# The tile tables of a graph layer, built by sums over partitions on TensorE in place of a loop on VectorE

## The chip, the cores and the metric

The kernel runs on one core of one Trainium2 chip. The metric is the device time of one execution in microseconds (us), the median of three runs. Of the core's engines the text speaks of TensorE (PE in the profile, its weight loads PEld), VectorE (DVE), ScalarE (ACT), GpSimd (POOL) and SyncE, which here only issues transfers (SP).

## What is computed

A graph layer and a layer of routed experts, on 3125 nodes of 256 values and 53125 edges. Cut to what matters here:

```
# x: (3125, 256), src, dst: (53125,), edge_attr: (53125, 256); dst is sorted
h = layernorm(x)
for every edge e, with heads = src and tails = dst:
    message_fwd[e]  = [h[src], edge, h[src] + edge, h[src] * edge] @ W_fwd.T  + b_fwd     # goes to node dst[e]
    message_back[e] = [h[dst], edge, h[dst] + edge, h[dst] * edge] @ W_back.T + b_back    # goes to node src[e]
agg = mean of the messages at each node
x = x + layernorm(leaky_relu(agg) + h) * gamma + beta
x = x + one expert of 32 for each node, chosen by the largest router logit, applied to layernorm(x)
```

The kernel sums the rows ahead of the weights: for each node it adds up h, edge and h * edge over its edges, 769 numbers with the count, and multiplies by the weights afterwards.

## The kernel before

Nodes lie in 25 blocks of 128 (NBLK). Edges are grouped by the block of their node, once by dst (TO in the code) and once by src (FROM), and each group is padded to whole tiles of 128 edges, with at most 440 tiles (TILES) to a direction.

**The setup** (the first 217 us) counts the edges of each block, ranks them, normalises x, sums and transposes the weights, and fills tables in DRAM. VectorE runs most of it, one step behind the other: the helper `done` gives each instruction a semaphore and waits for it before the next. GpSimd clears parts of one large SBUF tensor, the arena, beside it: L426 after the ranks, L428 when the normalised rows have been stored, L432 when VectorE has signalled `slots_ready` at L763. SyncE issues the transfers in the order of its program: after the edge table (L285) it issues two transfers that fill the experts' row table in DRAM with ones (L289), and then waits for `tables_done`, `wt_read` and `flag_ready` (L291 to L294) before it loads the first edge tiles (L309, L313).

**The tile tables** are the part that changes, L766 to L805, all on VectorE. For each of the 440 tile numbers they hold: the block of the tile in each direction (`tile_blk_i`), the first node of its block (`first_n`), and the place of its first edge (`first_e`, `tile_rows_i`). `tend` has, in each partition alike, the number of tiles up to the end of each block, so that the block of tile t is the count of blocks b with t >= tend[b]. A loop of 24 rounds (L776 to L788) adds one comparison at a time, on a tile of 128 x 440 where every partition holds the same numbers:

```
v.scalar_tensor_tensor(tbv[:, :, FROM], tile_n, tend[:, bass.ds(b + FROM * NBLK, 1)], tbv[:, :, FROM], ALU.is_ge, ALU.add)
v.tensor_scalar(step_t, tile_n, tend[:, bass.ds(b + TO * NBLK, 1)], sm(9, NBLK - 1)[:, bass.ds(b, 1)], ALU.is_ge, ALU.mult)
v.scalar_tensor_tensor(tbv[:, :, TO], tile_n, tend[:, bass.ds(b + TO * NBLK, 1)], tbv[:, :, TO], ALU.is_ge, ALU.add)
v.tensor_tensor(delta_t, delta_t, step_t, ALU.add)
```

They are L779, L783, L785 and L788. Ahead of the loop stand two clears (L767, L768) and four steps of 25 columns (L770 to L773); behind it L791 to L805 turn the sums into the tables, and L806 signals `flag_ready`. TensorE waits for it (L1063) before it transposes the weights (L1072), ScalarE copies these out (L522, `wt_read`), GpSimd passes it on as `tables_done` (L445), and SyncE starts the first loads. VectorE clears two more parts of the arena meanwhile (L809, L812).

**The first pass** (to about 1340 us) takes 440 tiles by dst: load, a gather of rows by GpSimd (L449), a one-hot matrix by ScalarE, a product by VectorE (L838), two products on TensorE (L1084, L1085), an addition into the arena (L853), and a scatter of each tile to the order by src by GpSimd (L458). For each pair of tiles VectorE also makes the scatter's addresses (L826, L829, L832). **The second pass** takes the 440 tiles by src. Then come the layer's dense part and the experts.

Of the kernel before, what the change touches and what calls it, by code (L numbers as in the profile page):

```python
# [5 lines left out]
ALU = mybir.AluOpType  # L6
ACT = mybir.ActivationFunctionType
AX = mybir.AxisListType

P = 128  # L10
# [3 lines left out]
NBLK = (N + P - 1) // P  # L14
# [5 lines left out]
TILES = -(-((E + NBLK * (P - 1)) // P) // UNROLL) * UNROLL  # L20
# [16 lines left out]
TO, FROM = 0, 1  # L37


def gnn_ffn(nc, x, src, dst, edge, w_fwd, b_fwd, w_back, b_back, gamma, beta,  # L40
# [4 lines left out]
    with ctx:  # L45
        def sb(name, cols, dt=F32, rows=P):
            return ctx.enter_context(nc.sbuf_tensor(name, [rows, cols], dt))

        def sem(name):
            return ctx.enter_context(nc.semaphore(name))  # L50
# [15 lines left out]
        def carve(cols, dt=F32):  # L66
            words = cols if dt in (F32, I32) else (cols + 1) // 2
            assert at[0] + words <= NBLK * SB
            a = at[0]
            at[0] = a + words  # L70
            assert at[0] <= NBLK * SB
            v = arena[:, a:a + words]
            return v if dt == F32 else v.bitcast(dt)
# [15 lines left out]
        empty = carve(SENT)  # L89
        EDGES_END = at[0]  # L90
        tile_n = carve(TILES)
        tile_b = carve(2 * TILES)
        step_t = carve(TILES)
        delta_t = carve(TILES)
        rows_f = carve(2 * TILES)
        sorted_f = carve(4)
        TILES_END = at[0]
# [21 lines left out]
        first_n = sb("first_n", TILES)  # L119
        iota_f = sb("iota_f", P)  # L120
        ident = sb("ident", P)
        before = sb("before", P)
        ones_m = sb("ones_m", P)
        small = sb("small", 18 * 2 * NBLK + 1)
        tile_blk_i = sb("tile_blk_i", 2 * TILES, I32, 1)
# [9 lines left out]
        def sm(i, cols=2 * NBLK, dt=F32):  # L135
            v = small[:, i * 2 * NBLK:i * 2 * NBLK + cols]
            return v if dt == F32 else v.bitcast(dt)
# [31 lines left out]
        ps = [ctx.enter_context(nc.psum_tensor(f"ps{i}", [P, 1024], F32)) for i in range(4)]  # L169
# [19 lines left out]
        zeroed = sem("zeroed")  # L189
        to_out, tables_done, u_step = sem("to_out"), sem("tables_done"), sem("u_step")  # L190
        disorder_ready, disorder_sum = sem("disorder_ready"), sem("disorder_sum")
        tb_done, td_done, te_done = sem("tb_done"), sem("td_done"), sem("te_done")
        flag_ready = sem("flag_ready")
        wsum_ready, wt_ready, wt_read = sem("wsum_ready"), sem("wt_ready"), sem("wt_read")
        meta_in = [sem(f"meta_in{u}") for u in range(UNROLL)]
# [40 lines left out]
        tot_ps = [ps[d][:, 0:NBLK] for d in range(2)]  # L236
        base_ps = [ps[d][:, 512:512 + NBLK] for d in range(2)]
        dis_ps = ps[2][:, 512:513]

# [8 lines left out]
        def _(sp):  # L250
# [46 lines left out]
            def load_tiles(k, with_edges):  # L297
                assert 2 * UNROLL == 16
                k16 = 16 * k if isinstance(k, int) else sp.snap(16 * k)
                for h in range(0, UNROLL, 4):  # L300
                    _, row = nc.values_load_multi_w_load_instructions(
                        tile_rows_i[0:1, bass.ds(k16 + 2 * h, 8)], engines=[mybir.EngineType.SP],
                        min_val=0, max_val=SLOTS + E - P,
                        skip_runtime_bounds_check_because="clamped to the tables when computed")
                    for u in range(h, h + 4):
                        sp.wait_ge(mm_done, k * UNROLL + u + 1)
                        if not isinstance(k, int):
                            sp.wait_ge(sent[u], k16)
                        sp.dma_start(Xi[:, u, 2 * D:], to_dram[bass.ds(row[2 * (u - h) + 1], P), :]).then_inc(meta_in[u], 16)  # L309
                        if with_edges:  # L310
                            e0 = nc.s_assert_within(row[2 * (u - h)], 0, E - P, skip_runtime_bounds_check_because="clamped "
                                                    "to the edges when computed")
                            sp.dma_start(Xv[:, u, D:2 * D], edge[bass.ds(e0, P), :]).then_inc(edges_in[u], 16)  # L313
# [301 lines left out]
        def _(v):  # L615
            steps = [0]

            def done(ins):

                steps[0] += 1  # L620
                ins.then_inc(v_step, 1)
                v.wait_ge(v_step, steps[0])
# [11 lines left out]
            tile_f, tend, off = sm(7), sm(14), sm(15)  # L634
# [128 lines left out]
            v.nop().then_inc(slots_ready, 1)  # L763


            tbv = tile_b.rearrange("p (d t) -> p t d", d=2)  # L766
            done(v.memset(tile_b, 0.0))  # L767
            done(v.memset(delta_t, 0.0))  # L768

            done(v.tensor_tensor_scan(sm(8, NBLK), ones_m[:, 0:NBLK], tot_ps[TO], 0.0, ALU.mult, ALU.add))  # L770
            done(v.tensor_tensor(sm(8, NBLK), sm(8, NBLK), tot_ps[TO], ALU.subtract))
            done(v.tensor_tensor(sm(8, NBLK), sm(8, NBLK), tile_f[:, TO * NBLK:(TO + 1) * NBLK], ALU.subtract))
            done(v.tensor_tensor(sm(9, NBLK - 1), sm(8, NBLK)[:, 1:NBLK], sm(8, NBLK)[:, 0:NBLK - 1], ALU.subtract))  # L773
            v.nop().then_inc(tb_done, 1)
            v.nop().then_inc(td_done, 1)
            with v.Fori(1, NBLK) as b1_:  # L776
                b = b1_ - 1
                v.wait_ge(tb_done, b1_)
                v.scalar_tensor_tensor(tbv[:, :, FROM], tile_n, tend[:, bass.ds(b + FROM * NBLK, 1)],  # L779
                                       tbv[:, :, FROM], ALU.is_ge, ALU.add)  # L780
                v.wait_ge(td_done, b1_)

                v.tensor_scalar(step_t, tile_n, tend[:, bass.ds(b + TO * NBLK, 1)], sm(9, NBLK - 1)[:, bass.ds(b, 1)],  # L783
                                ALU.is_ge, ALU.mult).then_inc(te_done, 1)
                v.scalar_tensor_tensor(tbv[:, :, TO], tile_n, tend[:, bass.ds(b + TO * NBLK, 1)],  # L785
                                       tbv[:, :, TO], ALU.is_ge, ALU.add).then_inc(tb_done, 1)
                v.wait_ge(te_done, b1_)
                v.tensor_tensor(delta_t, delta_t, step_t, ALU.add).then_inc(td_done, 1)  # L788
            v.wait_ge(tb_done, NBLK)
            v.wait_ge(td_done, NBLK)  # L790
            done(v.tensor_copy(tile_blk_i[:, :], tile_b[0:1, :]))  # L791
            done(v.tensor_scalar(first_n[:, :], tbv[:, :, TO], float(P), None, ALU.mult))

            done(v.tensor_scalar(step_t, tile_n, float(P), -1.0, ALU.mult, ALU.add))
            done(v.tensor_scalar(delta_t, delta_t, sm(8, NBLK)[:, 0:1], None, ALU.add))
            done(v.tensor_tensor(delta_t, delta_t, step_t, ALU.add))
            done(v.tensor_scalar(first_e[:, :], delta_t, in_order, None, ALU.mult))
            rf = rows_f.rearrange("p (t f) -> p t f", f=2)
            done(v.tensor_scalar(rf[:, :, 0], delta_t, float(E - P), None, ALU.min))
# [41 lines left out]
            def sums_of(d, k, last):  # L841
                _, blocks = nc.values_load_multi_w_load_instructions(
                    tile_blk_i[0:1, bass.ds(k * UNROLL, UNROLL)], engines=[mybir.EngineType.DVE],
                    min_val=0, max_val=NBLK - 1,
                    skip_runtime_bounds_check_because="a count of at most NBLK - 1 comparisons that hold")
                for u in range(UNROLL):
                    if not last or u + AHEAD < UNROLL:
                        product(d, k, u + AHEAD)
                    sums = arena[:, bass.ds(blocks[u] * SB + d * SW, SW)]
                    n = k * UNROLL + u  # L850
                    v.wait_ge(mm_done, n + UNROLL + 1)
                    v.wait_ge(summed, n + RING)
                    v.tensor_tensor(sums, sums, ps[u % RING][:, 0:SW], ALU.add).then_inc(summed, 1)  # L853
# [189 lines left out]
        def _(pe):  # L1043
# [10 lines left out]
            for d in (FROM, TO):  # L1054
# [3 lines left out]
                                 start=True, stop=True).then_inc(base_ready, 1)  # L1058
            pe.wait_ge(disorder_ready, 1)
            nc.tensor.matmul(dis_ps, ones_m[0:RP, :], sorted_f[0:RP, 0:1], start=True, stop=True).then_inc(disorder_sum, 1)  # L1060

            pe.wait_ge(wsum_ready, 2)
            pe.wait_ge(flag_ready, 1)  # L1063
            ws = w_raw.rearrange("p (d o i) -> p d o i", d=2, o=2)
            for i in range(6):
                if i >= 3:
                    pe.wait_ge(wt_read, i - 2)
                for j in range(2):
                    d, kk = (2 * i + j) // 6, (2 * i + j) % 6
# [7 lines left out]
            with pe.Fori(0, 2 * GROUPS) as k:  # L1077
                for u in range(UNROLL):
# [7 lines left out]
                                     stop=True).then_inc(mm_done, 1)  # L1086
# [61 lines left out]
            for i in range(2):  # L1148
                nc.tensor.matmul(ps[0][:, i * 512:i * 512 + half], before[:, :], M[:, i * half:(i + 1) * half],
                                 start=True, stop=True)  # L1150
                last = nc.tensor.matmul(ps[1][:, i * 512:i * 512 + half], ones_m[:, :], M[:, i * half:(i + 1) * half],
                                        start=True, stop=True)
# [71 lines left out]
```

## Time and profile before

| | us |
|---|---|
| three runs | 2445.01, 2448.12, 2453.02 |
| median | 2448.12 |
| profiled execution, first to last instruction (its span, the one time that the profile has of it) | 2438.5 |
| of it: setup, to the first load of an edge tile | 216.65 |
| VectorE busy in the whole span | 1635.6 (67%) |
| TensorE busy | 1676.3 (69%) |
| GpSimd busy | 1432.7 (59%) |

The profile names a group of instructions by engine, line of the kernel, and the tiles written and read. A timeline row has the start, the duration, the engine and line, and in brackets how long the engine had been idle before and what ended that. A window row has the busy time of each engine in a stretch with the number of instructions that begin in it, then the granted TensorE clock (1.00 is all of it), the share of the 16 transfer engines' time that was used, and GB/s.

### The profile page before, as it was taken

The page shows a single profiled execution, that of the slowest core. Times are in us where ns is not written, and L with a number is a line of the kernel's source. Part 1 is how long each engine was busy: PE and PEld are TensorE (multiplying, and loading weights), DVE is VectorE, ACT ScalarE, POOL GpSimd, SP SyncE. Part 2 cuts the span into 40 slices and gives each one's busy share as a digit, 9 for nine tenths or more (in the row PEclk, how much of TensorE's full clock was granted, in tenths as well). Part 3 has the DMA queues.
Part 4 walks back from the last instruction along what each step waited for, and adds up shares of the span by engine and source line. Part 5 has one row for each costly group of instructions (what it writes and reads, how often), then busy time and mean ns, then how long its engine had stood idle before and what let it go on. Part 6 is the DMA issues. An engine that isn't in the chain of part 4 may idle for free.

```text
span 2438.5 us, 39981 instructions
## 1 busy us (share of the span) xinstructions
PE 1676.3 (69%) x5230; PEld 1005.0 (41%) x5231; DVE 1635.6 (67%) x3448; ACT 1126.6 (46%) x3350; POOL 1432.7 (59%) x1446
## 2 busy tenths in 40 slices
PE   0002666666666666666666799999999888852991
PEld 0001333333333333333333455555555477742881
DVE  8897555555555555555555799999999857761222
ACT  0003666666666666666666455555555433320210
POOL 4333777777777777777777677777777500004003
PEclk9998888888888888888889999999999999975655
DMA  5242555555555555555555466666666611402334
GB/s 191 85 147 74 149 153 151 154 152 152 153 149 154 153 152 152 153 151 153 155 152 143 141 205 199 200 205 201 204 199 204 153 45 33 92 16 79 103 95 123
DMA packets 322972, 349.05 MB, mean 143 GB/s; under 512 B 112687, under 2 KB 279183, under 8 KB 322701
## 3 DMA queue, kind: packets, MB, share of 16 engines
q1 hardware_dynamic: 248746, 164.85, 24.9%
q0 software_dynamic: 66144, 176.68, 23.7%
q10 hardware_dynamic: 8064, 7.34, 0.9%
q14 instruction: 14, 0.11, 0.0%
q8 instruction: 4, 0.07, 0.0%
HBM read 260.25 MB, written 91.71 MB: 144 GB/s over the span
## 4 chain that ended last, share of the span: by engine, by line
PE 30%; issue 24%; POOL 22%; DVE 11%; DMA 10%; DVEq 1%; POOLq 1%; SPq 1%; ACT 0%; ACTq 0%
PE ps L1084 15%; POOL X L449 12%; POOL rows_by_src L458 9%; PE ps L1085 7%; DMA rows_by_src<-X,slot_to 4%; DMA X<-to_table 2%; PE ps L1179 2%; DMA X<-h_rows,X 1%; PE ps L1192 1%; PE ps L1176 1%; PE ps L1105 1%; POOL rows_by_expert L497 1%; PE ps L1163 1%; DVE arena L643 1%; DMA X<-outputs_by_expert,rows 1%
## 5 line engine op out<-in xcount | busy, mean ns | idle before, releaser
L1084 PE MATMUL ps<-X,PROH 128*128 128x512 f32 x1760 | 1021.0, 664 | 409.6 <-DVE PROH L838 408.7
L449 POOL DMA_INDIRECT X<-h_rows,X x880 | 844.7, 960 | 365.8 <-issue 217.2
L853 DVE TENSOR_TENSOR arena<-arena,ps 128x769 f32 x880 | 835.6, 950 | 30.9 <-PE ps L1085 29.6
L838 DVE TENSOR_TENSOR PROH<-X 128x256 f32<-128x256 f32 x880 | 377.9, 429 | 434.1 <-DMA X<-h_rows,X 323.9
L530 ACT ACTIVATE PROH<-dist,ones_m 128x128 f32<-128x128 f32 x880 | 353.4, 402 | 608.4 <-PE ps L1085 575.8
L1084 PEld LDWEIGHTS ps<-X,PROH 128*128 128x128 f32 x1760 | 345.6, 209 | 547.6 <-DVE PROH L838 500.8
L1085 PE MATMUL ps<-PROH 128*128 128x257 f32 x1760 | 562.2, 403 | 0.0
L1085 PEld LDWEIGHTS ps<-PROH 128*128 128x128 f32 x1760 | 361.0, 205 | 479.7 <-issue 479.7
L458 POOL DMA_INDIRECT rows_by_src<-X,slot_to x440 | 445.5, 1013 | 134.1 <-issue 132.6
L527 ACT ACTIVATE dist<-iota_f,key_blk 128x128 f32<-128x128 f32 x440 | 176.6, 401 | 14.3
L527 ACT ACTIVATE dist<-iota_f,X 128x128 f32<-128x128 f32 x440 | 170.6, 388 | 14.1 <-DMA X<-rows_by_src 14.0
L545 ACT ACTIVATE key_blk<-key_dst,first_n 128x1 f32<-128x1 f32 x440 | 129.6, 295 | 53.9
L1105 PE MATMUL ps<-w_gnn,X 128*128 128x256 f32 x600 | 140.0, 383 | 0.0
L542 ACT ACTIVATE key_dst<-late,X 128x1 f32<-128x1 f32 x440 | 129.6, 295 | 14.4
L491 POOL TENSOR_TENSOR arena<-arena,X 128x256 f32 x25 | 18.5, 738 | 190.8 <-DMA arena<-in_x_dram 190.8
L539 ACT ACTIVATE late<-X,first_e 128x1 f32<-128x1 int32 x440 | 123.8, 281 | 12.8 <-DMA X<-to_table 6.4
L507 POOL DMA_INDIRECT X<-outputs_by_expert,rows x25 | 24.3, 971 | 173.0 <-DMA outputs_by_expert<-X 159.6
L1105 PEld LDWEIGHTS ps<-w_gnn,X 128*128 128x128 f32 x600 | 110.2, 190 | 13.5 <-DVE X L898 0.5
L1056 PE MATMUL ps<-small,ones_m 125*128 125x25 f32 x4 | 1.2, 392 | 129.8 <-DVE arena L707 129.8
L1025 DVE COPY X<-ps 64x128 f32<-64x128 f32 x56 | 12.9, 283 | 112.4 <-PE ps L1187 112.4
L1163 PE MATMUL ps<-ident,X 128*128 128x128 f32 x112 | 27.1, 421 | 52.8 <-DMA X<-rows_by_expert 52.8
L424 POOL TENSOR_TENSOR arena<-arena 125x425 f32<-125x425 f32 x25 | 37.5, 1501 | 41.5 <-DVE arena L650 39.9
(185 smaller groups left out, 1144.5 us busy)
## 6 DMA issues: line engine op xcount, KB each, us to landing
X<-rows_by_src SPq DMA_DIRECT2D x440, 129.0 KB
X<-in_edge_attr_dram SPq DMA_DIRECT2D x440, 128.0 KB
X<-h_rows,X POOLq DMA_INDIRECT x880, 3.1
rows_by_expert<-ones_m SPq DMA_DIRECT2D x2, 3584.0 KB, 31.9
X<-rows_by_expert SPq DMA_DIRECT2D x56, 128.0 KB, 2.3
outputs_by_expert<-X ACTq DMA_DIRECT2D x56, 128.0 KB, 1.7
X<-to_table SPq DMA_DIRECT2D x440, 3.0 KB
rows_by_src<-X,slot_to POOLq DMA_INDIRECT x440, 2.8
```

What stands on the lines that cost most here:

```text
L449: g.indirect_dma_start(out=Xv[:, u, at_:at_ + D], out_offset=None, in_=table_rows[:, :], in_offset=bass.IndirectOffsetOnAxis(ap=Xi[:, u, 2 ...
L458: g.indirect_dma_start(out=from_dram[:, :], out_offset=bass.IndirectOffsetOnAxis(ap=slot_to[:, u:u + 1], axis=0), in_=Xv[:, u, D:D + SENT] ...
L527: a.activation(dist[:, (u % 2) * P:(u % 2 + 1) * P], iota_f[:, :], ACT.Square, bias=key).then_inc(dist_ready, 1)
L530: a.activation(OHv[:, u % RING, :], dist[:, (u % 2) * P:(u % 2 + 1) * P], ACT.Relu, scale=-1.0, bias=ones_m[:, 0:1]).then_inc(oh_ready, 1)
L539: a.activation(late[:, w:w + 1], Xi[:, u, 2 * D + EDGE:2 * D + EDGE + 1], ACT.Relu, scale=-1.0, bias=first_e[:, bass.ds(n, 1)]).then_inc(l ...
L542: a.activation(key_dst[:, w:w + 1], late[:, w:w + 1], ACT.Identity, scale=4096.0, bias=Xv[:, u, 2 * D + NDST:2 * D + NDST + 1]).then_inc(k ...
L545: a.activation(key_blk[:, u:u + 1], key_dst[:, w:w + 1], ACT.Identity, bias=first_n[:, bass.ds(n, 1)]).then_inc(key_done, 1)
L838: v.tensor_tensor(PRv[:, u % RING, 0:D], Xv[:, u, 0:D], Xv[:, u, D:2 * D], ALU.mult).then_inc(prod_ready, 1)
L853: v.tensor_tensor(sums, sums, ps[u % RING][:, 0:SW], ALU.add).then_inc(summed, 1)
L1084: nc.tensor.matmul(acc[:, 0:512], OHv[:, u % RING, :], Xv[:, u, 0:2 * D], start=True, stop=True)
L1085: nc.tensor.matmul(acc[:, 512:SW], OHv[:, u % RING, :], PRv[:, u % RING, :], start=True, stop=True).then_inc(mm_done, 1)
L1105: last = nc.tensor.matmul(ps[2][:, 0:D], ST[:, d, kk, :], w_gnn[:, (d * 6 + kk) * D:(d * 6 + kk + 1) * D], start=(d == 0 and kk == 0), sto ...
```

## The change

The loop, its two clears and its semaphores go. Partition b of a tile of 24 partitions takes over block b: three products with the identity matrix put `tend` of both directions and the step of the edge numbers into the diagonal, one sum over columns brings them to one number per partition (`at_part`), and one comparison for each direction gives a tile of 24 x 440 zeros and ones (`past`). TensorE sums these over the partitions: a product with ones for each direction (the block numbers) and one with `jump` (24 x 128, the steps) for the edge numbers, all 128 rows of the result alike. VectorE then reads the three results from PSUM. The two additions behind the loop (L795, L796) become one instruction. The tables in the arena grow from 3084 to 3291 columns, so that the clear at L809 takes 207 columns more and that at L426 as many less.

```diff
--- before.py
+++ after.py
@@ -89,9 +89,12 @@
         empty = carve(SENT)
         EDGES_END = at[0]
         tile_n = carve(TILES)
-        tile_b = carve(2 * TILES)
         step_t = carve(TILES)
         delta_t = carve(TILES)
+        past = carve(2 * TILES)
+        at_part = carve(4)
+        jump = carve(P)
+        own = carve(3 * NBLK)
         rows_f = carve(2 * TILES)
         sorted_f = carve(4)
         TILES_END = at[0]
@@ -189,7 +192,7 @@
         zeroed = sem("zeroed")
         to_out, tables_done, u_step = sem("to_out"), sem("tables_done"), sem("u_step")
         disorder_ready, disorder_sum = sem("disorder_ready"), sem("disorder_sum")
-        tb_done, td_done, te_done = sem("tb_done"), sem("td_done"), sem("te_done")
+        past_ready, tiles_summed = sem("past_ready"), sem("tiles_summed")
         flag_ready = sem("flag_ready")
         wsum_ready, wt_ready, wt_read = sem("wsum_ready"), sem("wt_ready"), sem("wt_read")
         meta_in = [sem(f"meta_in{u}") for u in range(UNROLL)]
@@ -236,6 +239,8 @@
         tot_ps = [ps[d][:, 0:NBLK] for d in range(2)]
         base_ps = [ps[d][:, 512:512 + NBLK] for d in range(2)]
         dis_ps = ps[2][:, 512:513]
+        blk_ps = [ps[3][:, 512:512 + TILES], ps[3][:, 0:TILES]]
+        delta_ps = ps[2][:, 0:TILES]
 
 
 
@@ -763,37 +768,30 @@
             v.nop().then_inc(slots_ready, 1)
 
 
-            tbv = tile_b.rearrange("p (d t) -> p t d", d=2)
-            done(v.memset(tile_b, 0.0))
-            done(v.memset(delta_t, 0.0))
-
             done(v.tensor_tensor_scan(sm(8, NBLK), ones_m[:, 0:NBLK], tot_ps[TO], 0.0, ALU.mult, ALU.add))
             done(v.tensor_tensor(sm(8, NBLK), sm(8, NBLK), tot_ps[TO], ALU.subtract))
             done(v.tensor_tensor(sm(8, NBLK), sm(8, NBLK), tile_f[:, TO * NBLK:(TO + 1) * NBLK], ALU.subtract))
             done(v.tensor_tensor(sm(9, NBLK - 1), sm(8, NBLK)[:, 1:NBLK], sm(8, NBLK)[:, 0:NBLK - 1], ALU.subtract))
-            v.nop().then_inc(tb_done, 1)
-            v.nop().then_inc(td_done, 1)
-            with v.Fori(1, NBLK) as b1_:
-                b = b1_ - 1
-                v.wait_ge(tb_done, b1_)
-                v.scalar_tensor_tensor(tbv[:, :, FROM], tile_n, tend[:, bass.ds(b + FROM * NBLK, 1)],
-                                       tbv[:, :, FROM], ALU.is_ge, ALU.add)
-                v.wait_ge(td_done, b1_)
-
-                v.tensor_scalar(step_t, tile_n, tend[:, bass.ds(b + TO * NBLK, 1)], sm(9, NBLK - 1)[:, bass.ds(b, 1)],
-                                ALU.is_ge, ALU.mult).then_inc(te_done, 1)
-                v.scalar_tensor_tensor(tbv[:, :, TO], tile_n, tend[:, bass.ds(b + TO * NBLK, 1)],
-                                       tbv[:, :, TO], ALU.is_ge, ALU.add).then_inc(tb_done, 1)
-                v.wait_ge(te_done, b1_)
-                v.tensor_tensor(delta_t, delta_t, step_t, ALU.add).then_inc(td_done, 1)
-            v.wait_ge(tb_done, NBLK)
-            v.wait_ge(td_done, NBLK)
-            done(v.tensor_copy(tile_blk_i[:, :], tile_b[0:1, :]))
-            done(v.tensor_scalar(first_n[:, :], tbv[:, :, TO], float(P), None, ALU.mult))
+
+            B = NBLK - 1
+            diag = ident[0:B, 0:B]
+            done(v.tensor_tensor(own[0:B, 0:B], tend[0:B, TO * NBLK:TO * NBLK + B], diag, ALU.mult))
+            done(v.tensor_tensor(own[0:B, B:2 * B], tend[0:B, FROM * NBLK:FROM * NBLK + B], diag, ALU.mult))
+            done(v.tensor_tensor(own[0:B, 2 * B:3 * B], sm(9, B)[0:B, :], diag, ALU.mult))
+            done(v.tensor_reduce(at_part[0:B, 0:3], own[0:B, 0:3 * B].rearrange("p (f b) -> p f b", f=3), AX.X, ALU.add))
+            for d in (TO, FROM):
+                done(v.tensor_scalar(past[0:B, d * TILES:(d + 1) * TILES], tile_n[0:B, :], at_part[0:B, d:d + 1], None,
+                                     ALU.is_ge))
+            done(v.tensor_scalar(jump[0:B, :], ones_m[0:B, :], at_part[0:B, 2:3], None, ALU.mult))
+            v.nop().then_inc(past_ready, 1)
+
+            v.wait_ge(tiles_summed, 1)
+            done(v.tensor_copy(tile_blk_i[:, TO * TILES:(TO + 1) * TILES], blk_ps[TO][0:1, :]))
+            done(v.tensor_copy(tile_blk_i[:, FROM * TILES:(FROM + 1) * TILES], blk_ps[FROM][0:1, :]))
+            done(v.tensor_scalar(first_n[:, :], blk_ps[TO], float(P), None, ALU.mult))
 
             done(v.tensor_scalar(step_t, tile_n, float(P), -1.0, ALU.mult, ALU.add))
-            done(v.tensor_scalar(delta_t, delta_t, sm(8, NBLK)[:, 0:1], None, ALU.add))
-            done(v.tensor_tensor(delta_t, delta_t, step_t, ALU.add))
+            done(v.scalar_tensor_tensor(delta_t, delta_ps, sm(8, NBLK)[:, 0:1], step_t, ALU.add, ALU.add))
             done(v.tensor_scalar(first_e[:, :], delta_t, in_order, None, ALU.mult))
             rf = rows_f.rearrange("p (t f) -> p t f", f=2)
             done(v.tensor_scalar(rf[:, :, 0], delta_t, float(E - P), None, ALU.min))
@@ -1058,6 +1056,13 @@
                                  start=True, stop=True).then_inc(base_ready, 1)
             pe.wait_ge(disorder_ready, 1)
             nc.tensor.matmul(dis_ps, ones_m[0:RP, :], sorted_f[0:RP, 0:1], start=True, stop=True).then_inc(disorder_sum, 1)
+
+            pe.wait_ge(past_ready, 1)
+            B = NBLK - 1
+            for d in (TO, FROM):
+                nc.tensor.matmul(blk_ps[d], ones_m[0:B, :], past[0:B, d * TILES:(d + 1) * TILES], start=True, stop=True)
+            nc.tensor.matmul(delta_ps, jump[0:B, :], past[0:B, TO * TILES:(TO + 1) * TILES],
+                             start=True, stop=True).then_inc(tiles_summed, 1)
 
             pe.wait_ge(wsum_ready, 2)
             pe.wait_ge(flag_ready, 1)
```

## Rows read from the trace of the kernel before

**Rows 1.** Windows of the setup; the columns are told under the table above

```profile
154.00:204.00 50.00, 0.00 (x0) 0.00 (x0) 49.89 (x95) 0.00 (x0) 0.00 (x0) 1.00 0.29 87
173.00:216.60 43.60, 4.32 (x24) 4.11 (x24) 41.60 (x72) 3.37 (x6) 0.00 (x0) 1.00 0.00 0
```

**Rows 2.** Timeline of VectorE and GpSimd, 141 to 154 us

```profile
141.08 12.26 POOL L432 MEMSET arena<- 128x14587 f32 x1 [6.93 <-DVEq L763]
...
141.32 0.79 DVE L767 MEMSET arena<- 128x880 f32 x1 [1.85 <-issue]
...
142.73 0.21 DVE L770 TENSOR_TENSOR_SCAN small<-ones_m,ps 128x25 f32<-128x25 f32 x1
...
143.41 0.18 DVE L773 TENSOR_TENSOR small<-small 128x24 f32<-128x24 f32 x1
...
145.08 8.50 DVE L783 TENSOR_SCALAR arena<-arena,small 128x440 f32<-128x440 f32 x1
```

**Rows 3.** Groups by line, 140 to 217 us: count, busy us, mean ns, idle before

```profile
L783 DVE TENSOR_SCALAR arena<-arena,small 128x440 f32<-128x440 f32 x24 | 19.9, 828 | 0.0
L779 DVE SCALAR_TENSOR_TENSOR arena<-arena,small 128x440 f32<-128x440 f32 x24 | 15.9, 664 | 0.9 <-DVEq L774 0.9
```

**Rows 4.** Timeline from the end of the loop to the first load

```profile
203.65 0.61 DVE L791 CAST tile_blk_i<-arena 1x880 int32<-1x880 f32 x1
...
204.72 0.39 DVE L794 TENSOR_SCALAR arena<-arena 128x440 f32<-128x440 f32 x1
205.14 0.45 DVE L795 TENSOR_SCALAR arena<-arena,small 128x440 f32<-128x440 f32 x1
205.63 0.62 DVE L796 TENSOR_TENSOR arena<-arena 128x440 f32<-128x440 f32 x1
206.28 0.45 DVE L797 TENSOR_SCALAR first_e<-arena 128x440 f32<-128x440 f32 x1
...
214.15 2.54 DVE L812 MEMSET arena<- 128x2975 f32 x1 [0.69 <-DVE arena L809]
...
216.65 0.38 SPq L309 DMA_DIRECT2D X<-to_table  x1
```

**Rows 5.** Timeline of GpSimd and VectorE at 88 us

```profile
88.59 4.27 POOL L426 MEMSET arena<- 128x5004 f32 x1
88.68 4.57 DVE L737 CAST arena<-arena 125x425 int32<-125x425 f32 x1 [5.31 <-POOL arena L424]
```

**Rows 6.** Timeline of VectorE and TensorE: comparable instructions elsewhere in the kernel

```profile
137.87 0.60 DVE L745 TENSOR_REDUCE arena<-arena 125x1 f32<-125x425 f32 x1
...
227.62 1.02 PE L1084 MATMUL ps<-X,PROH 128*128 128x512 f32 x2
228.48 0.60 PE L1085 MATMUL ps<-PROH 128*128 128x257 f32 x2
...
2179.62 0.26 DVE L967 TENSOR_SCALAR w_gnn<-w_gnn,rows 128x32 f32<-128x32 f32 x1
...
2179.99 1.70 PE L1149 MATMUL ps<-w_gnn,before 128*128 128x400 f32 x2 [2.82 <-DVEq L968]
...
2185.73 0.58 DVE L974 COPY w_gnn<-ps 128x400 f32<-128x400 f32 x1 [5.85 <-PE ps L1151]
```

**Rows 7.** Window inside the products of L1149 and L1151

```profile
2182.00:2184.00 2.00, 2.00 (x4) 1.01 (x3) 0.00 (x0) 0.00 (x0) 0.00 (x0) 0.50 0.00 0
```

**Rows 8.** Line L898 by itself: duration min, median, max in ns, first and last start

```profile
L898 DVE SCALAR_TENSOR_TENSOR X<-X,arena,ps x25: 471/481/482, 1966.9 to 2161.7; 128x256 f32<-128x256 f32 x25
```

**Rows 9.** Issue of the fill of the experts' row table, on SyncE

```profile
135.59 23.67 SPq L289 DMA_DIRECT2D rows_by_expert<-ones_m  x2
```

**Rows 10.** Windows at the end of that fill

```profile
160.00:172.00 12.00, 0.00 (x0) 0.00 (x0) 12.00 (x23) 0.00 (x0) 0.00 (x0) 1.00 1.00 298
172.50:173.00 0.50, 0.00 (x0) 0.00 (x0) 0.50 (x2) 0.00 (x0) 0.00 (x0) 1.00 0.20 56
```

**Rows 11.** Line L458 by itself, first pass: duration min, median, max in ns

```profile
L458 POOL DMA_INDIRECT rows_by_src<-X,slot_to x440: 978/1016/1269, 224.4 to 1355.7; - x147
```

## The prediction

> **What bounds the kernel now.** I read three views in this order. First the windows of the setup: between 154 and 204 us VectorE is busy for 49.89 of 50 us and no other engine starts anything, and from 173 us to the first load of an edge tile the transfers stand still too (share 0.00) [rows 1]. So in that stretch one engine sets the time, and what is taken from it comes off the start of everything behind it. Second the timeline just before and after the loop, which gives the two anchors of the sum: L770 starts at 142.73 us [rows 2] and L797, the first step of the tables that the change leaves alone, at 206.28 us [rows 4]. The change has to be priced between these two. Third the same timeline for what else runs there: GpSimd's clear of the arena (L432), from 141.08 for 12.26 us, to 153.34 [rows 2]. The first L783 begins at 145.08 and takes 8.50 us, to 153.58, where the other 23 take (19.9 - 8.5) / 23 = 0.50 us each [rows 2, 3]. It ended 0.24 us after the clear: a tensor_scalar of this form did not get through while GpSimd's clear was writing. The short steps L770 and L773, in the middle of the same clear, took their usual 0.2 us [rows 2], and L779, a scalar_tensor_tensor, has a mean of 664 ns with its first one in the clear, too. So 8 us of the loop's time are not the loop's: they belong to the clear, and removing the loop doesn't remove them if the new code issues such an instruction in the same place. It does (the comparison).
>
> **The change, part by part.** (1) The clears L767 and L768 go: L770 moves from 142.73 to 141.32, where L767 stood, 1.41 us earlier; L773 then ends at 142.18 instead of 143.59 [rows 2].
>
> (2) Added on VectorE, each with its wait. Three masks of 24 x 24, each like L773, 0.18 and some 0.03 to the next [rows 2]: to 142.86. A sum over 72 columns: L745 took 0.60 for 425 columns [rows 6], a step of 24 takes 0.18, so 0.23 by a line between them, and it ends at about 143.1. If masks and sum can't pass beside the clear either, they come after it and cost 0.9 us more; if they can, nothing.
>
> (3) The first comparison (tensor_scalar, 440 columns, one scalar per partition) is issued at 143.1 and waits for L432: I let it end at 153.58, as L783 did. Unknown is whether 24 partitions instead of 128 change that; the other end is 0.49 us after its issue, at 143.6, and it is a rival below. Second comparison: 0.49 from L795 to L796 [rows 4], to 154.07. `jump`: L967 took 0.26 for 32 columns, L795 0.45 for 440 [rows 6, 4], so 0.30 for 128 and 0.04 of wait: 154.41. The signal takes 0.11, as from L967's end to the first product of L1149 [rows 6]: TensorE starts at 154.5.
>
> (4) Three fp32 products of 440 columns on TensorE, a wait that is new to VectorE, with everything left of the tables queued behind it. Nearest row: L1149 and L1151 are four products of 400 columns, from 2179.99 to the copy L974 at 2185.73 [rows 6], 5.74 us at a granted clock of 0.50, the 1.2 GHz level [rows 7]. Scaled to three of 440: 5.74 x 3/4 x 1.1 = 4.74 us, hand-over included. The other end is the 2.4 GHz level: the product of 512 columns at 227.62 is followed by the next line's 0.86 us later [rows 6], so three of 440 would take 2.2 us, 2.6 with the hand-over. I take 4.74, since TensorE comes out of idle time here as it does ahead of L1149, 2.82 us there [rows 6]: VectorE goes on at 159.24. The Trainium skill ("TensorE: Matmul & The Clock Gate", section "Wait — 56ns, not 53.3ns?") gives N / 1.2 GHz from start to start of cold matmuls, an estimated 0.37 us for 440 columns and 1.1 us for the three, which would make the gain 47.5 us. The trace does not agree for fp32: four products of 400 columns in 5.74 us are 1.4 us apiece, four times that.
>
> On TensorE itself the 24 transposes of the weights queue behind the new wait. They wait for `flag_ready` anyway, which comes later from the same VectorE chain: nothing.
>
> (5) Three reads of PSUM by VectorE take the place of L791 (0.61) and L792. L974 took 0.58 for 400 columns [rows 6], so 0.62 and 0.04 of wait for 440: 1.98 for three, to 161.22. `step_t` as before, 0.42 from L794 to L795 [rows 4]: 161.64. One instruction instead of L795 and L796, with an operand in PSUM: L898 takes 481 ns for 256 columns [rows 8], plus 184 at about 1.05 ns is 0.67, with the wait 0.71: L797 starts at 162.35 instead of 206.28. That is 43.93 us, with the loop's 24 rounds, its registers and semaphores all inside the two anchors.
>
> (6) The arena: L812 clears 2975 columns in 2.54 us [rows 4], 0.85 ns each. L809 gets 207 more, 0.18 us, hidden: SyncE's first load starts at 216.65 without waiting for VectorE's clears, and L812 ended at 216.69; VectorE is next needed when the tile has arrived. L426 gets 207 less: 5004 in 4.27 us, and the cast L737 behind it, of the kind that doesn't pass, was held for 4.57 us, to the clear's end [rows 5]. So the path gains 0.18 us.
>
> Sum: 43.93 + 0.18 = 44.1 us. From L797 to the first load nothing changes (10.37 us [rows 4]). Against the profiled execution this is a span of 2438.5 - 44.1 = 2394.4; the median of the runs, 2448.12, lies 9.6 above that span with the launch around it, and I carry that over: 2404.0 us.
>
> **What is late next.** The fill of the experts' rows (L289), issued at 135.59 [rows 9], keeps the transfers fully busy from 160 to 172 us and is nearly done in the half microsecond to 173 [rows 10]. Its cover was the loop: the first load came 44 us after it. Now that load is issued at 216.65 - 44.1 = 172.55, on the same queue, right behind the fill's end. I cost this at 0 to 0.5 us and take 0. But it is a stop: a table stage that ends still earlier only brings the load into the fill, so that all my uncertainties in the direction of a larger gain are worth about half a microsecond.
>
> **Rivals.** A, the forecast above: 2404. B, the comparison isn't held by the clear, because it touches 24 partitions. Then TensorE starts at 144.4, the PSUM reads end at 151.1, `step_t` (a tensor_scalar) is held in its place to 153.58, and L797 starts at 154.3, 52 us early. The fill lets only about 44.6 of them through: 2403.5. Against it: L783, L737 and the clear [rows 2, 5] show a hold for the whole rest of the clear, not a slower pace. The Trainium skill ("SBUF — State Buffer", section "Who interferes with whom") says that issue order, not an operation's shape, decides who blocks; no row here shows it for 24 partitions. C, the start of the tile loop meets the fill: loads, and code that the engines fetch for the loop, come late by 2 to 8 us, since transfers that stood idle [rows 1] are now full at that point [rows 10]: 2406 to 2412. For it: the coincidence is within half a microsecond; against it: the fill ends whatever else happens. D, no change: something else ends at about 216 us. In the trace nothing runs that could, with transfers at 0 and every engine but VectorE idle [rows 1]; I leave it as a remainder at 2448. E, slower: the first pass takes another rhythm. GpSimd's scatter L458 takes 1016 ns at the median and up to 1269 [rows 11]; the address step L829, a tensor_scalar, runs once for each pair of tiles beside it. If the new start set the two so that each of these 220 steps held one scatter for the longest time, that costs 220 x 0.253 = 55.7 us, and the time is 2404.0 + 55.7 = 2460, 12 us slower than before; from 174 held scatters on the gain is gone. Against it: every tile is brought into step by semaphores, not by the start, and with the median at 1016 few are held now.
>
> **The numbers.** A 0.72, B 0.07, C 0.15, D 0.03, E 0.03. The likeliest is A, 2404. The runs before spread from 3.1 below to 4.9 us above their median, and a new median may do as much; with the half microsecond of the fill below, and above the 0.9 of (2) and most of C, the range is 2397 to 2413. A difference under 0.3% (7 us) can't be told from no change in this kernel; A, B and C are all faster by more: 0.94, within 0.3% 0.03, slower 0.03.
>
> **What would show it.** Right: in the changed profile the first comparison takes about 10 us and ends within 0.3 us of L432's end; the three products span 4 to 5 us; L797's successor starts near 162.2 us, the first load near 172.5, and the later stages have their old lengths. Wrong step by step: a comparison of 0.5 us (B); products that take 3 us or less (the clock); a gap between the first load and the first gather that is longer than before (C). The forecast falls if the first load comes later than about 180 us, or if the first pass is longer than before by more than a few us.

## The result, and the profile after

The changed kernel takes 2405.23 us in the median of four runs (2403.32 to 2406.13), the kernel before 2449.56 beside it. The ratio is 0.9823, with a 95% interval of 0.9809 to 0.9838: 40 to 47 us less, 43 or 44 in the middle. The forecast was 2404.0, in a range of 2397 to 2413. The profiled execution has a span of 2401.5 us and took 2403.32 as a run, so the launch around a span is 1.8 us, not the 9.6 that the prediction carried over.

The timeline of the changed kernel, from GpSimd's clear to the first gather; L783 are the two comparisons (the row shows the first alone), L795 answers to L797 of [rows 4], L1077 to the transposes L1072, L314 to the first load L309:

```profile
140.93 12.25 POOL L437 MEMSET arena<- 128x14587 f32 x1 [6.95 <-DVEq L768]
140.96 0.21 DVE L771 TENSOR_TENSOR_SCAN small<-ones_m,ps 128x25 f32<-128x25 f32 x1 [1.66 <-issue]
...
142.48 0.22 DVE L781 TENSOR_REDUCE arena<-arena 24x3 f32<-24x72 f32 x1
142.73 10.69 DVE L783 TENSOR_SCALAR arena<-arena 24x440 f32<-24x440 f32 x1
...
154.31 3.29 PE L1063 MATMUL ps<-arena,ones_m 24*128 24x440 f32 x4 [15.38 <-DVEq L786]
...
157.41 1.67 PE L1064 MATMUL ps<-arena 24*128 24x440 f32 x2
...
159.11 0.60 DVE L789 CAST tile_blk_i<-ps 1x440 int32<-1x440 f32 x1 [4.91 <-PE ps L1064]
...
...
161.46 0.68 DVE L794 SCALAR_TENSOR_TENSOR arena<-ps,small,arena 128x440 f32<-128x440 f32 x1
162.17 0.45 DVE L795 TENSOR_SCALAR first_e<-arena 128x440 f32<-128x440 f32 x1
...
166.11 5.35 PE L1077 MATMUL ps<-ident,X 128*128 128x128 f32 x24 [7.03 <-DVEq L804]
...
171.50 0.60 ACT L527 ACTIVATE w_gnn<-ps 128x512 f32<-128x512 f32 x1 [0.26 <-PE ps L1077]
...
174.39 0.38 SPq L314 DMA_DIRECT2D X<-to_table  x1
...
176.91 1.14 POOL L454 DMA_INDIRECT X<-h_rows,X  x1 [23.72 <-DMA X<-to_table]
```

The short steps end at 142.70, and the first comparison then takes 10.69 us, to 153.42, where GpSimd's clear ended at 153.18: the picture of [rows 2], with 24 partitions in place of 128. TensorE starts at 154.31, its last product ends at 159.08. L795 starts at 162.17, where L797 stood at 206.28 [rows 4]: 44.11 us earlier. Up to here the trace follows the sum to some tenths at each step, and to a tenth in the whole. The first load is at 174.39 instead of 216.65, only 42.26 us earlier, and the first gather at 176.91, also 42.26 (it was at 219.17 before). So 1.85 us were lost between L795 and the first load, a stretch that the prediction had left unchanged. SyncE waits there for two things, the copies of the weights and GpSimd's signal `tables_done`, and both came later. The 24 transposes take 5.35 us instead of 4.32, and ScalarE's last copy of the weights ends at 172.10, 9.93 us after L795's start; before, it was 8.99 (206.28 to 215.27). But SyncE doesn't start its 1.3 us of preparation at 172.10: it waits 1.0 us more, for the signal of L450, as the last row of its waits says (L320 is the instruction behind them; us in total, times, longest):

```profile
SPq L320 <- POOLq L450: 1.0, 1, 1.0
```

In the kernel before, the signal came 2.1 us ahead of the last copy (213.2 against 215.27); now it comes behind it. So the signal alone sets the first load, and the later copies cost nothing beside it.

Line views of GpSimd's queue show why it is late: the load of the flag into a register, the branch over the code for unsorted edges, the signal (minimum, median and maximum in ns, then first and last start in us). First the kernel before, then the changed one:

```profile
L437 POOLq TENSOR_LOAD <-flag_i x1: 491/491/491, 210.2 to 210.2; - x1
L439 POOLq COMPARE_BRANCH  x1: 50/50/50, 210.7 to 210.7; - x1
L445 POOLq EVENT_SEMAPHORE  x1: 17/17/17, 213.2 to 213.2; - x1
```

```profile
L442 POOLq TENSOR_LOAD <-flag_i x1: 1207/1207/1207, 166.1 to 166.1; - x1
L444 POOLq COMPARE_BRANCH  x1: 50/50/50, 167.3 to 167.3; - x1
L450 POOLq EVENT_SEMAPHORE  x1: 17/17/17, 173.1 to 173.1; - x1
```

The load of the flag takes 1207 ns instead of 491, and from the branch to the signal go 5.8 us instead of 2.5. Windows of the changed kernel in this stretch (the columns as in [rows 1]: the last three are the granted clock, the transfers' share and GB/s):

```profile
160.00:172.00 12.00, 5.35 (x24) 4.98 (x24) 8.36 (x12) 3.49 (x6) 0.00 (x0) 1.00 1.00 297
172.00:172.50 0.50, 0.00 (x0) 0.00 (x0) 0.00 (x0) 0.09 (x1) 0.00 (x0) 1.00 0.50 146
```

In the kernel before, the transfers stood still while GpSimd did this [rows 1]; now they are full to 172 us and still at 0.50 in the half microsecond behind it, the end of the fill [rows 9, 10].

### The profile page after: what moved, and what is told of

Its sections match the earlier page's. It is cut to its first block, busy times and chain, and to the rows that moved or that the text cites. A ratio compares the mean times of both kernels' runs of the same rounds, so it can differ in the third digit from the quotient of the medians.

```text
span 2401.5 us, 39779 instructions
## 1 busy us (share of the span) xinstructions
PE 1680.9 (70%) x5236; PEld 1006.5 (42%) x5237; DVE 1585.9 (66%) x3357; ACT 1126.9 (47%) x3350; POOL 1435.0 (60%) x1446
## 4 chain that ended last, share of the span: by engine, by line
PE 30%; issue 23%; POOL 21%; DMA 13%; DVE 10%; DVEq 1%; POOLq 1%; SPq 1%; ACT 0%; ACTq 0%
PE ps L1089 14%; POOL X L454 12%; POOL rows_by_src L463 8%; PE ps L1090 7%; DMA rows_by_src<-X,slot_to 5%; DMA X<-to_table 4%; PE ps L1184 2%; DMA X<-h_rows,X 2%; PE ps L1197 1%; PE ps L1181 1%; PE ps L1110 1%; PE ps L1168 1%; POOL rows_by_expert L502 1%; DVE arena L648 1%; DMA X<-outputs_by_expert,rows 1%
```

## The experiments

**The fill ahead of the edge table.** The changed kernel, with the two transfers of the fill moved:

```diff
+            for c in range(D // P):
+                sp.dma_start(xs_dram[:, c * P:(c + 1) * P]...).then_inc(xs_init, 16)
             sp.wait_ge(meta_ready, 1)
             sp.dma_start(to_dram[SLOTS:SLOTS + E, :]...).then_inc(linear_out, 16)
-            for c in range(D // P):
-                sp.dma_start(xs_dram[:, c * P:(c + 1) * P]...).then_inc(xs_init, 16)
```

> The changed kernel, with the fill of the experts' rows issued right behind the store of the normalised rows (112 us) instead of behind the edge table (135 us), so that it has landed before the tile tables are done. In the changed kernel GpSimd needs 5.8 us from its branch (167.3) to tables_done (173.1), against 2.5 us before the change, and the first load starts at 174.4. Theory (the loop had covered the fill; now GpSimd's way past the branch runs while all transfers are busy with it): back to about 2.5 us, tables_done near 169.8, SyncE released by wt_read at 172.1 instead, first load near 173.4, time about 1 us lower (2404.2). Rival (the branch is late because VectorE reaches it earlier, whatever the transfers do): still 5.8 us, first load 174.4, time unchanged at 2405.2.

GpSimd's rows of this kernel, and its timeline from the last copy of the weights:

```profile
L443 POOLq TENSOR_LOAD <-flag_i x1: 491/491/491, 166.2 to 166.2; - x1
L445 POOLq COMPARE_BRANCH  x1: 50/50/50, 166.7 to 166.7; - x1
L451 POOLq EVENT_SEMAPHORE  x1: 17/17/17, 169.3 to 169.3; - x1
```

```profile
171.57 0.60 ACT L528 ACTIVATE w_gnn<-ps 128x512 f32<-128x512 f32 x1 [0.21 <-PE ps L1078]
173.56 0.39 SPq L315 DMA_DIRECT2D X<-to_table  x1
...
176.09 1.14 POOL L455 DMA_INDIRECT X<-h_rows,X  x1 [22.79 <-DMA X<-to_table]
```

The branch is back at 2.6 us and the flag's load at 491 ns: the transfers were the cause, and the rival falls. SyncE is released by the copy of the weights at 172.17, and the first load is at 173.56, 0.83 us earlier. Not all of the 1.85 us come back, since the transposes take 5.30 us here too and their copies now come last. The time, 2405.36 us (2398.95 to 2406.03, ratio 0.9823, 0.979 to 0.9855), shows nothing of so small a step: the stages behind the setup vary by more from one execution to the next.

**The same in the kernel before.** The edit is the one above.

> The kernel before the change, with its loop, and the fill early as in e1. Theory (the loop covered the fill completely): no change, 2449.6, first load at 216.6. Rival (the fill costs the setup something in either kernel, so that e1's gain isn't a cover that the change took away): 1 us or more lower, with the first load before 216.

2448.48 us in ten runs, ratio 1.0003 (0.9987 to 1.0019), first load at 217.14. Under the loop the fill had cost nothing; it was the change that took its cover away.

**Comparisons with two inputs.** The changed kernel, with x >= s written as max(x, s) == x:

```diff
-                done(v.tensor_scalar(past[...], tile_n[0:B, :], at_part[0:B, d:d + 1], None, ALU.is_ge))
+                done(v.scalar_tensor_tensor(past[...], tile_n[0:B, :], at_part[0:B, d:d + 1], tile_n[0:B, :],
+                                            ALU.max, ALU.is_equal))
-            done(v.tensor_scalar(jump[0:B, :], ones_m[0:B, :], at_part[0:B, 2:3], None, ALU.mult))
+            done(v.scalar_tensor_tensor(jump[0:B, :], ones_m[0:B, :], at_part[0:B, 2:3], ones_m[0:B, :], ALU.mult, ALU.mult))
```

> The changed kernel, with the two comparisons and jump written as scalar_tensor_tensor with a second SBUF input instead of tensor_scalar; the fill stays. Theory (only a tensor_scalar in SBUF is held by GpSimd's clear): the first comparison takes 0.7 instead of about 10.7 us, TensorE starts near 144.5, step_t (still a tensor_scalar) is held to about 153.4, first_e starts near 154.5 instead of 162.2, 7.7 us earlier; but the first load then meets the fill, whose end (172.6) lets through only 2 to 3 us of it: first gather near 174.5 instead of 176.9, time about 2403. Rival 1 (every VectorE instruction that touches so much SBUF is held): no change, 2405.2. Rival 2 (the fill doesn't hold up the loads): all 7.7 us arrive, 2397.5.

The timeline (L783 both comparisons, L792 `first_n` from PSUM, L794 `step_t`, L796 `first_e`), and a window of what follows:

```profile
141.13 12.25 POOL L437 MEMSET arena<- 128x14587 f32 x1 [7.13 <-DVEq L768]
...
142.92 1.36 DVE L783 SCALAR_TENSOR_TENSOR arena<-arena 24x440 f32<-24x440 f32 x2
...
150.85 0.62 DVE L792 TENSOR_SCALAR first_n<-ps 128x440 f32<-128x440 f32 x1
151.50 2.12 DVE L794 TENSOR_SCALAR arena<-arena 128x440 f32<-128x440 f32 x1
...
154.37 0.45 DVE L796 TENSOR_SCALAR first_e<-arena 128x440 f32<-128x440 f32 x1
...
167.81 2.42 SPq L314 DMA_DIRECT2D X<-to_table  x1
...
174.40 1.14 POOL L454 DMA_INDIRECT X<-h_rows,X  x1 [21.02 <-DMA X<-to_table]
```

```profile
168.00:172.00 4.00, 0.00 (x0) 0.00 (x0) 0.00 (x0) 0.00 (x0) 0.00 (x0) 0.50 0.95 292
```

The two comparisons take 1.36 us together, in the middle of the clear. L792 is a tensor_scalar too, with its input in PSUM, and passes in 0.62 us; L794, a tensor_scalar from SBUF to SBUF, is held once more until 153.62. So the form of the instruction decides, not its 440 columns. This is what the Trainium skill says ("SBUF — State Buffer", section "Who interferes with whom"): a VectorE instruction in a mode that uses both of its SBUF ports, which a tensor_scalar can enter, is shut out by a GpSimd instruction that was issued first until that ends, while one with two SBUF inputs isn't by a GpSimd instruction that only writes; the trace agrees, with 0.7 us against 10.69, though no row names the mode. `first_e` is at 154.37, 7.8 us earlier than in the changed kernel. Of these the first gather keeps 2.5: the first load is issued at 167.81 into transfers that are busy at 0.95 until 172, takes 2.42 us to issue, and GpSimd's first gather comes at 174.40, as the theory had it. The time, 2399.28 us (2396.55 to 2402.54), lies between the theory's 2403 and rival 2's 2397.5, and nearer to the rival's; the trace decides against the rival, since 5.3 of the 7.8 us are gone at the first gather.

**Both.**

> Both edits: the fill early and the comparisons as scalar_tensor_tensor. Theory (clear and fill are the two stops on the table stage): first_e near 154.5, flag_ready near 158.3, weights copied near 164, first load near 165.5 instead of 174.4, time 2405.2 - 8.9 = 2396. Rival (one of the two isn't a stop): the sum of e1 and e2, about 2402.

```profile
154.26 0.45 DVE L797 TENSOR_SCALAR first_e<-arena 128x440 f32<-128x440 f32 x1
...
158.20 4.37 PE L1079 MATMUL ps<-ident,X 128*128 128x128 f32 x24 [8.77 <-DVEq L806]
...
164.69 0.39 SPq L315 DMA_DIRECT2D X<-to_table  x1
...
167.21 1.14 POOL L455 DMA_INDIRECT X<-h_rows,X  x1 [13.94 <-DMA X<-to_table]
```

First gather at 167.21, 9.7 us earlier than in the changed kernel, with `first_e` at the place of the run before (154.26). Time 2395.77 us in five runs (2394.46 to 2399.8), ratio to the kernel before 0.9795 (0.9768 to 0.9821). The eight runs of the changed kernel lie at 2399.25 to 2406.32, so this version beats both kernels, by some 8 us and 54 us; one of its five runs lies within the eight. The two stops stood one behind the other: taking away the first alone gave 2.5 us at the gather, the second alone 0.8, both together 9.7. Some 0.9 of the 9.7 are not the edits': the transposes took 4.37 us here, against 5.35 and 5.30 in the two single edits, and 8.9 were expected.

**The clear in eight pieces.** The changed kernel, with

```diff
-            g.memset(arena[:, NODES_END:EDGES_END], 0.0).then_inc(zeroed, 1)
+            piece = -(-(EDGES_END - NODES_END) // 8)
+            for c in range(NODES_END, EDGES_END, piece):
+                g.memset(arena[:, c:min(c + piece, EDGES_END)], 0.0).then_inc(zeroed, 1)
```

> The changed kernel, with GpSimd's clear (14587 columns, 12.25 us) cut into 8 instructions of 1824 columns, some 1.55 us each. Theory (a tensor_scalar of VectorE is held to the end of the clear's instruction in progress, and gets in between two): the two comparisons and jump each end at most about 1.6 us after their issue, TensorE starts between 145 and 148.5 instead of 154.3, first_e between 153 and 157 instead of 162.2; the fill then lets part of it through, time 2398 to 2402. Rival (GpSimd's next instruction keeps VectorE out as well, as the clear as a whole does): the first comparison still ends near 153.4, time 2405.

```profile
140.89 13.08 POOL L439 MEMSET arena<- 128x1824 f32 x8 [6.93 <-DVEq L770]
...
142.69 3.41 DVE L785 TENSOR_SCALAR arena<-arena 24x440 f32<-24x440 f32 x2
146.13 1.60 DVE L787 TENSOR_SCALAR arena<-ones_m,arena 24x128 f32<-24x128 f32 x1
...
155.71 0.45 DVE L797 TENSOR_SCALAR first_e<-arena 128x440 f32<-128x440 f32 x1
...
174.32 1.14 POOL L456 DMA_INDIRECT X<-h_rows,X  x1 [20.36 <-DMA X<-to_table]
```

The two comparisons (L785) take 3.41 us together and `jump` (L787) 1.60, about one piece (1.6 us) for each further instruction: VectorE gets in between two pieces, and what it waits for is the end of one instruction. `first_e` is at 155.71, 6.5 us earlier; through the fill the gather keeps 2.6 of it. Time 2403.44 us, of four runs from 2392.03 to 2405.42: above the 2398 to 2402 expected, and not to be told from the changed kernel.

**The products twice.**

```diff
-            for d in (TO, FROM):
+            for d in (TO, FROM, TO, FROM):
                 nc.tensor.matmul(blk_ps[d], ones_m[0:B, :], past[0:B, d * TILES:(d + 1) * TILES], start=True, stop=True)
+            nc.tensor.matmul(delta_ps, jump[0:B, :], past[0:B, TO * TILES:(TO + 1) * TILES], start=True, stop=True)
             nc.tensor.matmul(delta_ps, ...).then_inc(tiles_summed, 1)
```

> The changed kernel, with each of the three products of 440 columns issued twice (the second writes the same sums again). Theory (the products run at the 1.2 GHz level, on the path, 4.8 us for three with the hand-over): 4.4 us more to first_e, 166.6 instead of 162.2; of it about 3.8 us reach the first load (178.2 instead of 174.4), since GpSimd's way past the branch then lies behind the fill's end; time 2409. Rival 1 (the clock rises during the longer run of products): 2 to 3 us to first_e, time 2407. Rival 2 (the first load is set by the fill and not by the table stage): first load still 174.4, time 2405.

```profile
154.28 6.23 PE L1063 MATMUL ps<-arena,ones_m 24*128 24x440 f32 x8 [15.35 <-DVEq L786]
...
163.48 0.60 DVE L789 CAST tile_blk_i<-ps 1x440 int32<-1x440 f32 x1 [9.31 <-PE ps L1065]
...
166.54 0.45 DVE L795 TENSOR_SCALAR first_e<-arena 128x440 f32<-128x440 f32 x1
...
170.48 4.25 PE L1078 MATMUL ps<-ident,X 128*128 128x128 f32 x24 [7.04 <-DVEq L804]
...
176.84 0.38 SPq L314 DMA_DIRECT2D X<-to_table  x1
```

Three more products delay L795 by 4.37 us (166.54), 1.46 each, 3.3 ns for a column: all of it on the path, none at a faster rate. That is the rate of L1149's products where the granted clock reads 0.50 (1.34 us from one product of 400 columns to the next, 3.3 ns for a column) [rows 6, 7]. The first load moves by only 2.45 us (176.84), where 3.8 were expected: the transposes take 4.25 us here, 1.1 less than in the changed kernel, and the signal, at 174.4, comes ahead of the last copy again (175.47). Time 2409.44 us (2404.60 to 2413.86).

**The loop without the clear.** The kernel before, where GpSimd waits for `flag_ready` ahead of L432:

```diff
+            g.wait_ge(flag_ready, 1)
             g.memset(arena[:, NODES_END:EDGES_END], 0.0).then_inc(zeroed, 1)
```

> The kernel before, with GpSimd's last clear (L432) held back until flag_ready, so that the loop of 24 rounds runs with no clear beside it. Theory (8 us of the loop's time belonged to the clear): every L783 takes 0.50 us, L797 starts at 198.3 instead of 206.28; the clear then stands between flag_ready and tables_done, first load near 217 to 219, time about that of before. Rival (L783's first instance is slow for a reason of its own, as the loop's first round): 8.5 us again, L797 at 206.3.

Its timeline (L784 is the loop's first tensor_scalar, L798 answers to L797 of [rows 4]):

```profile
145.07 0.50 DVE L784 TENSOR_SCALAR arena<-arena,small 128x440 f32<-128x440 f32 x1
...
198.29 0.45 DVE L798 TENSOR_SCALAR first_e<-arena 128x440 f32<-128x440 f32 x1
...
202.23 12.26 POOL L433 MEMSET arena<- 128x14587 f32 x1 [68.09 <-DVEq L807]
...
208.51 0.38 SPq L309 DMA_DIRECT2D X<-to_table  x1
...
214.67 1.14 POOL L450 DMA_INDIRECT X<-h_rows,X  x1 [0.18 <-issue]
```

0.50 us instead of 8.50 for the first round, and 198.29 instead of 206.28: the 8 us did belong to the clear. The rest of the expectation missed: the first load is at 208.51, not near 218. GpSimd's signal behind the clear came at 205.6, while the clear ran to 214.49: the nop that signals didn't wait for the clear ahead of it. Only the first gather waited for the clear's end (214.67, 4.5 us earlier than before). The one run took 2435.08 us, against 2445.83 to 2451.21 for the kernel before beside it; one run doesn't say how much of that is the edit.

**The changed kernel again.**

> The changed kernel unaltered, for a second profile and more times. The two profiles differ by 37.0 us of span where the medians differ by 44.3. Theory (the profile of the kernel before was of an execution at the short end of its spread, and the stages behind the setup vary by a few us from one execution to the next in both kernels): first load again at 174.4 within 0.5, time 2403 to 2406, the first pass and what follows within 3 us of the first profile's lengths. Rival (the later stages are longer in the changed kernel, by some 5 us): the same lengths as in its first profile.

```profile
166.01 4.96 PE L1077 MATMUL ps<-ident,X 128*128 128x128 f32 x24 [7.04 <-DVEq L804]
...
174.30 0.38 SPq L314 DMA_DIRECT2D X<-to_table  x1
```

```profile
SPq L320 <- POOLq L450: 1.3, 1, 1.3
```

First load at 174.30, first gather at 176.8: the setup repeats to a tenth of a microsecond. The transposes took 0.39 us less than in the first profile, and the load came no earlier for it: SyncE waited 1.3 us for GpSimd's signal instead of 1.0. Four runs gave 2399.25 to 2406.32, median 2402.66, just under the 2403 to 2406 expected. The stretch from the first gather to the end of the span is 2220.7 us in this profile and 2224.6 in the first, 2219.3 in the profile of before. Over all profiles it runs from 2218.6 to 2223.5 in the three with the loop and from 2220.7 to 2228.1 in the seven without, and most of the spread sits in the experts' part. The first profiled pair (37.0 us of span) and the medians (44.3) differ for this reason. In the mean the stretch is 2220.5 us with the loop and 2225.2 without; the times don't bear a loss of that size out, as the medians are 44.3 and 46.1 us lower where the first gather is 42.3 earlier. A small systematic part can't be excluded: the dense part, from the first staging copy to the experts' one-hot step, is 228.0 to 228.2 us with the loop and 228.9 to 229.7 without it. Why is open; no run was made on it.

## Why the prediction came out, step by step

The mechanism was the forecast one (A), and its steps up to L795 held one by one. The clears: L771 starts at 140.96 (141.32 forecast, without the 0.18 of part (6)). Masks and sum pass beside the clear, to 142.70 (143.1 forecast). The hold: 153.42 against 153.58 forecast. TensorE's start: 154.31 against 154.5. The products: 4.80 us to VectorE's next step against 4.74. The reads and the rest of the tables: 162.17 against 162.35, 44.11 us earlier against 43.93 + 0.18. The 0.18 of the smaller clear L426 stands in the trace as well: L742, the cast of [rows 5], takes 4.39 us instead of 4.57.

Rival B was wrong about the 24 partitions, and right about where `step_t` would stop and that the fill would keep the rest: the run with two inputs shows both. Rivals D and E did not occur; the scatter's durations are 978, 1016 and 1270 ns, those of [rows 11].

Three steps missed. "From L797 to the first load nothing changes" is the one that counts: 12.22 us instead of 10.37. The prediction looked at what the first load itself would meet in the fill and priced that at 0 to 0.5; what met it was GpSimd's way to its signal, 4.0 us longer: 0.7 in the load of the flag and 3.3 behind the branch. The 2.1 us by which the signal had led the last copy hid the first part of it, and some 1.9 reached the first load. With the fill out of the way the signal is early again, as the run with the fill moved shows. That is the mechanism of rival C with a price just under its 2 to 8 us, beside A and not instead of it.

The second is in the same stretch: the prediction left the transposes at their old length. In the kernel before, one took 421 ns at first and 272 at the end; in the changed kernel each takes 418, so that the copies end 0.94 us later (minimum, median and maximum in ns, the kernel before first):

```profile
L1072 PE MATMUL ps<-ident,X x24: 272/421/449, 210.2 to 214.3; 128*128 128x128 f32 x24
L1077 PE MATMUL ps<-ident,X x24: 418/418/445, 166.1 to 171.0; 128*128 128x128 f32 x24
```

Beside the late signal this cost nothing; it costs something where the signal is early, as in the run with the fill moved. The granted-clock column reads 1.00 in both, so that the rows don't say why the rate stayed; over the profiles of these kernels the 24 take 4.1 to 5.4 us.

The third: the distance of 9.6 us between the profiled span and the median is not the launch (1.8 us) but an execution at the short end of the spread. The sum was carried to the right median all the same, because it was a difference; the forecast span of 2394.4 was 7 us low. And since the times don't resolve 2 us, the nearness of 2404.0 to 2405.23 is luck to that extent and says nothing about the 1.85 us that the setup lost.

The page sentence in part (4) compared cold matmuls of another number format. The Trainium skill ("FP8 and Floating Point Precision", section "TensorE Precision Notes") has four passes through the array for true fp32; with four times the N / 1.2 GHz of part (4), an estimate of 1.47 us for 440 columns, the trace agrees: 1.46 us for each product added.

## What to carry to other kernels

When a long loop on one engine goes, price what had run under it: here a GpSimd clear took 8 of the loop's 59 us, so that the new code inherited a wait of some 10 us, and a transfer of 7 MB lost its cover in the same move. Look at which form of an instruction its neighbour holds up before counting its columns; the same comparison cost 10.7 us in one form and 0.7 in another. Stops that stand in a row hide one another, so try their removal together: 2.5 and 0.8 us alone were 9.7 us together. And where two things must both have come, price the one that was early too: GpSimd's signal had 2.1 us to spare, and lost more than that.

## What was not expected of the hardware

GpSimd's way from its branch over a block of code to the next signal, and its load of a flag into a register, get longer while the transfers are full: from branch to signal 2.5 to 2.8 us where they are idle or the fill is over, 4.8 to 5.8 in the four profiles beside the fill; the flag's load 0.49 us, and 0.80 to 1.22 beside the fill. That this is code and data on their way through the same transfer engines is argued, not shown. In the setup the granted-clock column reads 1.00, while the products there ran at 3.3 ns for a column, the rate of L1149's products where it reads 0.50; early in the trace the durations tell the rate, not that column. And in the run of the loop without the clear a GpSimd nop signalled while the clear ahead of it still had 8.9 us to run.
